# A fused two-layer graph and transformer network: order of weight rounding in the attentions, order of two projections' weights, place of one transpose, width of the key norms

## The edit

It has four parts. Behind the heads of each attention ScalarE rounds 1, 2, 0, 1, 1, 1, 1, 1 quarters in place of one each. The performer's value weight goes ahead of its key weight in the loads, in the roundings and among the lows, and GpSimd makes the key weight's lows behind the `rstd` of the normalisation `LN_IN1`, not ahead of it. The turn of `att` moves from ahead of `ffn_v.0` to behind the projection `ffn_o`. The key norms (job `kn`) are products with two columns of `halves` (0 and 64), so that a tile has 8 columns, one a head, in place of 512, and the passes over them have 8 columns, too; they are spread to 64 columns a head where they are multiplied with the features.

```diff
-            "per_k", "per_v", "per_q", "per_o", "sp_q", "sp_k", "sp_v", "tm_q", "tm_k", "tm_v",
+            "per_v", "per_k", "per_q", "per_o", "sp_q", "sp_k", "sp_v", "tm_q", "tm_k", "tm_v",
...
-        + both("xT1") + ["r0.hid", "r0.out"] + both("ffn_q", "ffn_k") + ["attT", "ffn_v.0"]
+        + both("xT1") + ["r0.hid", "r0.out"] + both("ffn_q", "ffn_k") + ["ffn_v.0"]
         + attention_jobs("ffn") + both("ffn_o")
-        + ["xT2.0", "g.feat", "per_v.0", "xT2.1"] + ...
+        + ["attT", "xT2.0", "g.feat", "per_v.0", "xT2.1"] + ...
...
+QUARTERS_BEHIND = [[0], [1, 2], [], [3], [4], [5], [6], [7]]
...
-            pe.wait_ge(att_ready, 1)
-            turn_table("attT", att)
             per_token("ffn_v", XT, 0)
             attention("ffn", lambda: per_token("ffn_v", XT, 1))
             projected("ffn_o", "ffn")
             for c in range(DC):
                 low_ready(pe, quarter("graph", c))
+            pe.wait_ge(att_ready, 1)
+            turn_table("attT", att)
             turn_tile("xT2", XN, LN_IN1, 0)
...
-                        last = mm(ps[:, token(p)], lhs[:, p, token(t)], omega[:, 1, :] if job == "kf" else halves[:, :],
-                                  start=True, stop=True)
+                        if job == "kf":
+                            last = mm(ps[:, token(p)], lhs[:, p, token(t)], omega[:, 1, :], start=True, stop=True)
+                        else:
+                            last = mm(ps[:, 2 * p:2 * p + 2], lhs[:, p, token(t)], halves[:, 0:P:64], start=p == 0,
+                                      stop=p == HP - 1, skip_group_check=True)
...
-                v.tensor_scalar(PT[:, u, :], bank(n_job)[:, :], 1e-16, -0.5, ALU.max, ALU.mult)\
+                w = H if u < 2 else NT * N
+                v.tensor_scalar(PT[:, u, 0:w], bank(n_job)[:, 0:w], 1e-16, -0.5, ALU.max, ALU.mult)\
...
-                v.scalar_tensor_tensor(dst, PT[:, u, :], 1e-8, PR[:, u, :], ALU.max, ALU.mult).then_inc(phi_ready, 1)
+                if u < 2:
+                    ins = v.scalar_tensor_tensor(by_head(dst), PT[:, u, 0:H].unsqueeze(2).broadcast_to([P, H, 64]), 1e-8,
+                                                 by_head(PR[:, u, :]), ALU.max, ALU.mult)
+                else:
+                    ins = v.scalar_tensor_tensor(dst, PT[:, u, :], 1e-8, PR[:, u, :], ALU.max, ALU.mult)
+                ins.then_inc(phi_ready, 1)
...
-                s.activation(PT[:, u, :], PT[:, u, :], ACT.Exp)
+                w = H if u < 2 else NT * N
+                s.activation(PT[:, u, 0:w], PT[:, u, 0:w], ACT.Exp)
...
-                    round_quarter(quarters[h])
+                    for n in QUARTERS_BEHIND[h]:
+                        round_quarter(quarters[n])
...
-            take_whole("attT", attT[:, :, :].rearrange("p t n -> p (t n)"))
             weight_high("ffn_o")
             weight_high("graph")
             take_whole("ffn_v.0", V[:, 0, :, 0:P], by_pair)
-            attention("ffn", "per_k", "per_v")
+            attention("ffn", "per_v", "per_k")
+            take_whole("attT", attT[:, :, :].rearrange("p t n -> p (t n)"))
             turned_high("xT2", XT, [0])
...
-            for w in ("ffn_k", "ffn_v", "ffn_o", "graph", "per_k", "per_v"):
+            for w in ("ffn_k", "ffn_v", "ffn_o", "graph", "per_v"):
                 weight_low(w)
             rsqrt(LN_IN1)
-            weight_low("per_q")
+            for w in ("per_k", "per_q"):
+                weight_low(w)
```

More of the change, by code:

```diff
@@ L117 @@
         + by_half("mix.num") + both("mix.oT") + ["cntT"] + both("mix_p", "adj")
-        + both("xT1") + ["r0.hid", "r0.out"] + both("ffn_q", "ffn_k") + ["attT", "ffn_v.0"]
+        + both("xT1") + ["r0.hid", "r0.out"] + both("ffn_q", "ffn_k") + ["ffn_v.0"]
         + attention_jobs("ffn") + both("ffn_o")
-        + ["xT2.0", "g.feat", "per_v.0", "xT2.1"] + both("per_k", "g.msg") + ["per_v.1", "g.hid"] + both("per_q")
+        + ["attT", "xT2.0", "g.feat", "per_v.0", "xT2.1"] + both("per_k", "g.msg") + ["per_v.1", "g.hid"] + both("per_q")
         + ["g.zT"] + both("per.kf", "per.kn", "per.qf", "per.qn")
```

## The computation

```python
xn = _layernorm(x)
x = x + gcn(xn, edges) + elu_linear_attention(xn)
x = x + routed_gqa(_layernorm(x))                       # attention "ffn"
xn = _layernorm(x)
x = x + edge_weighted_gnn(xn, edge_weight, edges) + performer(xn)   # "g." and "per"
x = x + routed_block(x)              # attentions "sp" (spatial), "tm" (temporal), "cr" (cross), then an MLP
```

```python
def _positive_random_feature_map(v, omega):
    f = jnp.minimum(v @ omega, CLAMP_MAX)
    l2 = jnp.maximum(jnp.linalg.norm(v, axis=-1, keepdims=True), EPS)
    norm_term = jnp.maximum(jnp.exp(-0.5 * l2 * l2), EPS)
    return norm_term * jnp.exp(f)
K_ones = K_phi.sum(axis=2)
KV = einsum('bhsm,bhsd->bhmd', K_phi, V);  out = (Q_phi @ KV) / (Q_phi @ K_ones) @ Wo
```

## Where the time went without the edit

| | us |
|---|---|
| median of 3 runs | 362.0 |
| the three runs | 362.27, 356.92, 362.0 |
| the profiled execution's own time | 358.56 |
| its span | 356.8 |
| TensorE busy (matmul) | 329.6 (92%) |
| TensorE busy (weight load) | 280.3 (79%) |
| VectorE busy | 237.5 (67%) |
| ScalarE busy | 200.2 (56%) |
| GpSimd busy | 202.6 (57%) |
| mean granted TensorE clock | 0.995 of full speed |

### Its profile

One profiled execution on the slowest core, in us unless ns is written; L12 is line 12 of the kernel. 1 busy time (PEld: TensorE's weight loads), 2 busy tenths in 40 slices (PEclk: granted clock), 3 DMA queues, 4 the chain that ended last, 5 costly groups with the idle time before them and its releaser, 6 DMA issues. The chain is left out here.

```text
span 356.8 us, 6546 instructions
## 1 busy us (share of the span) xinstructions
PE 329.6 (92%) x2263; PEld 280.3 (79%) x2263; DVE 237.5 (67%) x451; ACT 200.2 (56%) x464; POOL 202.6 (57%) x177
## 2 busy tenths in 40 slices
PE   8999998988989699988879889999999989899996
PEld 8889896677866498976669667886899757799884
DVE  3999989644678731377598586428247697899800
ACT  4999539735897133246146797168454792566300
POOL 4899366114899250304316799468375991759910
PEclk9999999999999999999989999999999999999999
DMA  7970140009965450000008975416412462131000
GB/s 238 347 244 7 42 145 2 0 25 268 392 230 175 93 109 10 0 2 0 0 6 259 351 261 198 142 44 211 130 39 103 177 220 87 70 108 60 2 29 29
DMA packets 24402, 43.31 MB, mean 121 GB/s; under 512 B 3634, under 2 KB 3634, under 8 KB 24370
## 3 DMA queue, kind: packets, MB, share of 16 engines
q1 hardware_dynamic: 24082, 42.85, 36.9%
q10 hardware_dynamic: 288, 0.05, 0.1%
HBM read 42.37 MB, written 0.52 MB: 120 GB/s over the span
## 5 line engine op out<-in xcount | busy, mean ns | idle before, releaser
L1982 POOL TENSOR_TENSOR wl<-wraw,wh 128x512 fp32r<-128x512 f32 x124 | 168.3, 1357 | 63.5 <-ACT wh L1677 54.2
L1677 ACT CAST wh<-wraw 128x512 fp32r<-128x512 f32 (+1 forms) x136 | 78.8, 624 | 19.2 <-DMA wraw<-in_ffn_w 5.4
L564 PE MATMUL bank<-XT,wh 128*128 128x256 f32 x208 | 51.9, 287 | 1.7 <-POOL wl L1982 1.3
L564 PE MATMUL bank<-XT,wl 128*128 128x256 f32 x208 | 51.0, 283 | 0.0
L564 PEld LDWEIGHTS bank<-XT,wh 128*128 128x128 f32 x208 | 39.7, 191 | 3.5 <-issue 2.3
L564 PEld LDWEIGHTS bank<-XT,wl 128*128 128x128 f32 x208 | 39.8, 191 | 0.0
L1972 POOL TENSOR_TENSOR rstd<-ve,half 128x1 f32<-128x1 f32 x14 | 8.5, 606 | 49.0 <-DVE ve L1141 49.0
L1753 ACT ACTIVATE PR<-bank,nmax 128x256 f32<-128x256 f32 (+1 forms) x64 | 29.3, 471 | 6.8 <-DVE nmax L1300 3.7
L571 PE MATMUL bank<-XT,wh 128*128 128x256 f32 x208 | 28.7, 283 | 0.0
L1307 DVE COPY PT<-bank 128x512 f32<-128x512 f32 (+1 forms) x32 | 19.9, 649 | 13.0 <-PE bank L860 13.0
L571 PEld LDWEIGHTS bank<-XT,wh 128*128 128x128 f32 x208 | 26.6, 191 | 0.0
(11 more groups left out here) (304 smaller groups left out, 753.2 us busy)
## 6 DMA issues: line engine op xcount, KB each, us to landing
wraw<-in_weights SPq DMA_DIRECT2D x88, 256.0 KB, 3.6
wraw<-in_sp_w SPq DMA_DIRECT2D x22, 256.0 KB, 4.3
wraw<-in_ffn_w SPq DMA_DIRECT2D x20, 256.0 KB, 5.7
wraw<-in_tm_w SPq DMA_DIRECT2D x16, 256.0 KB, 7.2
rslot<-in_rows SPq DMA_DIRECT2D x9, 256.0 KB, 6.1
X<-in_x SPq DMA_DIRECT2D x2, 256.0 KB, 3.2
router_w<-in_routers SPq DMA_DIRECT2D x1, 512.0 KB
out<-ZN SPq DMA_DIRECT2D x2, 256.0 KB, 2.1
```

The lines of the kernel that those rows point to most:

```text
L564: mm(ps[:, f * N:(f + 1) * N], part[:, token(2 * (j % 2) + f)], src[0][:, c, :], start=begin, stop=False, skip_group_check=True)
L1677: s.copy(parts(k)[0], raw(k, choice)).then_inc(high_done, 1)
L1982: g.tensor_tensor(lo, raw(k, choice), hi.bitcast(F32), ALU.subtract).then_inc(low_done[0], 1)
```

## Expected

TensorE, busy 92% of the span, was taken to set the pace, so only its short waits and own instructions counted. Terms 1.5 + 0.4 + 0.7 + 0.9 = 3.5 us, about 1%, gave 358.0 us, range 353.0 to 361.0.

## Timing with the edit

Faster: a run takes 0.61% less time than it did.

| | before | after |
|---|---|---|
| median of 20 runs each (us) | 357.6 | 355.9 |
| lowest and highest run (us) | 356.66, 362.27 | 353.75, 358.31 |
| profiled execution's own time (us) | 358.56 | 356.33 |
| its span (us) | 356.8 | 354.5 |
| its mean granted clock | 0.995 | 0.986 |

The ratio of after to before is 0.9939, with a 95% interval of 0.9917 to 0.9960. Of 358 us that is 2.2 us less (1.4 to 3.0). The medians in the table are 1.7 us apart, which lies inside that interval. The kernel before has a median of 357.6 us over 20 runs, against 362.0 us over the first three: two of those three sat high.

A forecast was written before the change was run, and what follows sets the result against it.

The forecast's parts named there:

- roundings moved into ScalarE's idle time: Spatial, temporal and cross attention: head 3 starts one rounding, about 0.5 us, earlier in each, 1.5 us in all.
- The cross attention: Third attention counted for the new rounding order: head 3 about 0.5 us earlier, part of the 1.5 us.
- The lows: First attention: GpSimd stops before the output lows are formed, so TensorE's 0.7 us wait for them goes.
- its greatest danger: Keys' lows, made after the normalisation, arrive late; TensorE waits several us, kernel takes 364 us; slower by over 2%: chance 0.03.
- The table's gain: First attention: the edge table's copy and turn leave the stretch ahead, landing in TensorE's 1.5 us wait for normalised rows; 0.4 us.
- The key norms: Key features: two 0.68 us VectorE passes almost vanish, eight TensorE products shorten; both feed a 1.3 us wait; 0.9 us.

## Review

### Why the prediction was right, and where its terms were not

The kernel became faster by 2.2 us (1.4 to 3.0) where 3.5 us were forecast: the direction was right, and two of four terms were wrong. That 355.9 us lies in the stated range of 353.0 to 361.0 us says little for the sum: the range was wide enough to hold the kernel before as well (357.6 us).

**The main cause, as far as time proves one: roundings moved into ScalarE's idle time.** The order of the roundings alone made the kernel 1.4 us faster (ratio 0.9961, 0.9939 to 0.9984), the only part whose time alone is clear of noise. In the trace it gives 0.5 us in the spatial attention and 0.5 us in the temporal one: TensorE's wait for head 3's exponentials fell from 0.8 to 0.3 us in both, and nothing after it took that back, because TensorE has other projections to do behind the last scores. In the spatial attention VectorE then stood idle until TensorE came back to the last heads, for 6.38 us against 5.84 us before.

**The cross attention gave nothing.** The forecast counted 0.5 us there as well, 1.5 us in all. The wait for head 3 did fall, but VectorE was busy without a gap from the scores of heads 2 and 3 to the maxima of heads 6 and 7, which began 10.99 us after the first scores against 11.02 us before. The gain came back as a longer wait for head 7 (0.78 us against 0.45 us), and the stretch from the first scores to the output projection stayed at 17.87 us against 17.88 us. The failed step is that a wait that falls was taken for time won in all three attentions; what stands next in line wasn't followed.

**The lows were worth more than forecast, in the trace.** The forecast was 0.7 us, TensorE's wait for the output lows. With the keys' lows moved behind the normalisation alone, the two output lows took 1.47 us in place of 3.28 us, and the first normalised tile came 1.0 us earlier. Its time alone, ratio 0.9981 (0.9955 to 1.0008), can't show so little. VectorE's pass took 1.6 and 1.8 us while GpSimd subtracted and 0.7 us while GpSimd stood still. The Trainium skill (SBUF — State Buffer, "SBUF: two separate sides") says that VectorE with two SBUF inputs and a GpSimd operation that reads SBUF lock each other out of a shared port pair; by that rule a pass that meets GpSimd waits for the running one. The trace fits this: the stretched passes read two SBUF tiles, and so do GpSimd's. The keys' lows weren't late, which the forecast had named as its greatest danger: with the lows alone moved, the keys' projection started at 129.2 us (130.2 us before) and waited for nothing.

**The table's gain is about what was forecast, but only in part shown.** The forecast was 0.4 us, from a turn that leaves the stretch ahead of the first attention and falls into a wait. In the trace of the whole change TensorE takes 0.47 us less from the keys' last products to the first scores (3.80 us against 4.27 us). With the turn moved alone that way took 4.42 us, since TensorE waited 0.31 us there for the value weight's lows; its scores came 0.41 us earlier only because it had reached the place 0.56 us earlier. Behind the attention every kernel with the moved turn brings the normalised tile 0.20 us sooner after VectorE's addition. The time of the table alone, ratio 0.9984 (0.9957 to 1.0011), proves neither. In the whole change, lows and table together brought the first normalised tile 1.56 us forward (0.34 us up to the first scores, less than that time varies between traces, and 1.22 us behind them) where 1.1 us were forecast; 1.0 us of it is what the lows gave alone.

**The key norms gave nothing where 0.9 us were forecast.** Alone they measured 1.0011 (0.9984 to 1.0038). The forecast had two chains feeding the key features, two passes of VectorE cut to almost nothing and eight products of TensorE made shorter, and took both as time won. The step that failed first is the products: their 16 instructions took 107 ns each with 2 columns against 112 ns with 128, so the query products behind them came no earlier. The other is what stands between: VectorE works on the first query tile before it makes the key features, so the time saved on its passes ended as a wait for the query products (0.81 us). Leaving out 12 of these 16 instructions, with VectorE's work as it was, brought the features 1.33 us forward and left TensorE's wait at 1.32 us. The Trainium skill (TensorE: Matmul & The Clock Gate, "LDWEIGHTS (loading the stationary operand)") gives P / 1.2 ns for the load of a stationary operand of P columns. For 128 columns that is an estimate of 107 ns by that page. The spacing of 107 ns in the trace agrees, though the record of each single load there is 192 ns long, with 2 moving columns and with 128.

**The sum, made again from the traces** is 1.0 (order of the roundings) + 1.6 (lows and table) + 0 (norms) = 2.6 us, inside the measured 1.4 to 3.0 us. The four parts alone add up to 1.4 + 0.7 + 0.6 - 0.4 = 2.3 us by their ratios, but the interval of each of the last three holds a ratio of 1.

**What blurs it.** In the profiled execution of the changed kernel TensorE ran at half clock for 3.4 us behind the first normalised tile, and the 1.56 us won there were gone by the key features (38.26 us for the stretch against 36.71 us). That isn't the work of the change: the same half clock stood in the traces of three kernels with only one part each, one of which (the norms alone) leaves this place as it was. The timed runs say the same: the mean granted clock was 0.990 or less in 11 of 20 runs of the kernel after and in 19 of 35 runs of the kernel before. And the stretch up to the spatial attention's scores came out 1.18 us shorter in the changed kernel, which isn't the work of the change either: over eight traces that stretch took from 45.5 to 47.4 us, and two other kernels that hold the whole change, one with fewer norm products and one with added identity products, took 46.0 and 47.4 us. In the two profiled spans these two partly cancel, so that their difference of 2.3 us agrees with the measured 2.2 us partly by luck. The absolute forecast of 358.0 us also leaned on three early runs of the kernel before with a median of 362.0 us (less 3.5 us that would even be 358.5); 20 runs have 357.6 us.

### What to carry to other kernels

A wait that shrinks is a gain only if no engine behind it is already without gaps; follow the next one to the end of the stage. In a row of small float32 products as here, cut the number of products, each of which loads 128 columns of weights, and not the moving columns. When a pass gets shorter, look which other pass its engine's program puts ahead of the result that is waited for. Look for VectorE passes that take twice their usual time, and ask what GpSimd does meanwhile: moving GpSimd's work that isn't urgent past them cost nothing here, where the moved lows were still made in time.

### What was not expected of the hardware

Products with 2 moving columns took 107 ns per instruction against 112 ns with 128, both with 128 x 128 float32 weights.

The half clock behind the first attention came in four of eight profiled executions (the kernel after, and the order, the table and the norms alone) and cost 1.3 to 1.6 us each time, by the two groups of 36.7 and 38.0 to 38.3 us. It began in or right behind two waits of TensorE of 0.8 to 1.5 us, but the same waits passed at full clock in the other executions. What decides it stays open. The timed runs give a price as well: of 35 runs of the kernel before, the 19 with a mean granted clock of 0.990 or less took 358.6 us on average and the 16 with 0.993 or more 357.5 us. In which stage their clock fell isn't recorded.

TensorE's wait ahead of the spatial scores, for the low parts of the keys, was 0.82 us in the kernel before, 0.20 us in the kernel after, and 1.50 us in the kernel with identity products added in the graph part, though none of these differs in that stage. Ahead of the keys' high parts ScalarE rounds the last spatial weight and the first temporal one. From 195 us on it waited for the transfers of these two for 3.1, 1.5 and 3.3 us in the three traces, so the spread seems to come from the transfers; no run changed them.
